# ScalarE takes the two relus of a row in the order opposite to VectorE's

**Profile.** One profiled execution on the slowest core, in us unless ns is written; L12 is line 12 of the kernel. 1 busy time (PEld: TensorE's weight loads), 2 busy tenths in 40 slices (PEclk: granted clock), 3 DMA queues, 4 the chain that ended last, 5 costly groups with the idle time before them and its releaser, 6 DMA issues.

```text
span 3828.5 us, 107527 instructions
## 1 busy us (share of the span) xinstructions
PE 3432.3 (90%) x38156; PEld 1780.0 (46%) x38156; DVE 2521.6 (66%) x4789; ACT 2053.6 (54%) x4100; POOL 56.4 (1%) x96
## 2 busy tenths in 40 slices
PE   6988888946749999999999999999999999999998
PEld 2333333335625555545545544455444545555444
DVE  4555555515328777777777777677777777777776
ACT  4555555534525555555555555555555555555554
POOL 1000000000000000000000000000000000000000
PEclk9999999957879999999999999999999999999999
DMA  9999999947877777777777777777777776777774
GB/s 367 369 362 367 358 370 366 323 53 138 184 199 221 216 218 211 211 213 206 212 218 216 212 216 211 204 211 216 213 217 210 220 214 199 216 220 216 216 222 140
DMA packets 1283928, 897.30 MB, mean 234 GB/s; under 512 B 118065, under 2 KB 1232177, under 8 KB 1250481
## 3 DMA queue, kind: packets, MB, share of 16 engines
q1 hardware_dynamic: 1280384, 887.05, 76.6%
q0 software_dynamic: 3120, 3.76, 0.3%
HBM read 584.43 MB, written 306.18 MB: 233 GB/s over the span
## 4 chain that ended last, share of the span: by engine, by line
PE 74%; DMA 12%; SPq 6%; issue 5%; DVE 2%; ACT 1%; DVEq 0%; ACTq 0%
PE ps L573 39%; PE ps L534 13%; DMA arena<-in_x_dram 11%; PE ps L594 8%; PE ps L417 7%; PE ps L551 6%; SPq L291 1%; SPq L307 1%; SPq L256 1%; PE ps L506 1%; SPq L325 1%; SPq L268 1%; PE ps L489 1%; DMA row_spectra<-arena 1%; DVE arena L935 1%
## 5 line engine op out<-in xcount | busy, mean ns | idle before, releaser
L573 PE MATMUL ps<-arena,conv_w 64*64 64x512 f32 x12288 | 1563.5, 610 | 105.3 <-issue 105.2
L696 ACT ACTIVATE arena<-ps,bias 128x512 f32<-128x512 f32 x1024 | 686.7, 687 | 1191.6 <-DVE arena L935 1189.3
L935 DVE SCALAR_TENSOR_TENSOR arena<-ps,neg_bias,arena 128x512 f32<-128x512 f32 x1022 | 720.5, 747 | 667.3 <-PE ps L573 667.3
L573 PEld LDWEIGHTS ps<-arena,conv_w 64*64 64x64 f32 x12288 | 718.6, 135 | 844.3 <-issue 783.2
L948 DVE TENSOR_TENSOR arena<-ps,arena 128x512 f32<-128x512 f32 x1024 | 657.5, 684 | 27.9 <-PE ps L594 17.3
L534 PE MATMUL ps<-arena,tables 64*64 64x512 f32 x4096 | 562.0, 619 | 40.1 <-DVE arena L927 37.5
L417 PE MATMUL ps<-arena,tables 128*64 128x512 f32 x2048 | 491.1, 633 | 110.3 <-DMA arena<-in_x_dram 110.2
L650 ACT ACTIVATE arena<-arena 128x512 f32<-128x512 f32 x640 | 409.8, 644 | 323.2 <-DMA arena<-in_x_dram 317.2
L594 PEld LDWEIGHTS ps<-tables,arena 64*128 64x128 f32 x8192 | 336.3, 139 | 432.2 <-issue 432.1
L712 ACT ACTIVATE arena<-ps,norm 128x256 f32<-128x256 f32 x1024 | 492.4, 568 | 2.8 <-PE ps L551 2.8
L594 PE MATMUL ps<-tables,arena 64*128 64x64 f32 x8192 | 449.6, 229 | 2.6 <-issue 2.0
(11 more groups left out here) (70 smaller groups left out, 1003.2 us busy)
## 6 DMA issues: line engine op xcount, KB each, us to landing
arena<-in_x_dram SPq DMA_DIRECT2D x256, 1024.0 KB, 8.9
arena<-in_x_dram SPq DMA_DIRECT2D x1024, 256.0 KB, 4.3
out_dram<-arena SPq DMA_DIRECT2D x512, 256.0 KB, 3.0
out_dram<-arena SPq DMA_DIRECT2D x1024, 128.0 KB, 2.3
row_spectra<-arena SPq DMA_DIRECT2D x16, 2048.0 KB, 22.3
arena<-row_spectra SPq DMA_DIRECT2D x128, 256.0 KB, 3.2
arena<-in_L_conv_W_dram SPq DMA_DIRECT2D x32, 128.0 KB, 4.4
arena<-modes_out SPq DMA_DIRECT2D x32, 128.0 KB, 4.1
```

Of the source, the lines that this page charges most:

```text
L573: last = nc.tensor.matmul(ps[4 + g][to:to + 64, :], conv[rows, m, :], moving(g, m)[rows], start=(m == 0), stop=(m == 2))
L696: nc.scalar.activation(r[g][t_slot % 2], ps[4 + g][:, :], ACT.Relu, bias=bias[:, 0:1]).then_inc(r_done, 1)
L935: nc.vector.scalar_tensor_tensor(u[g][:, :, :, 1:P + 1], ps[4 + g][:, :].rearrange("p (a q j) -> p a q j", a=2, q=2), neg_bias[:, 0:1], gx ...
```

**Starting point.**

| | before |
|---|---|
| median of 3 runs | 3824.83 us (3814.97 to 3835.05) |
| the profiled execution | 3830.4 us, span 3828.5 us |
| TensorE (PE) busy | 3432.3 us, 90% |
| VectorE (DVE) busy | 2521.6 us, 66% |
| ScalarE (ACT) busy | 2053.6 us, 54% |
| mean granted TensorE clock | 0.943 |
| convolution L573, share of the chain that ended last | 39% |
| relu L696, 1024 of them | 687 ns each |
| next_u L935, 1022 of them | 747 ns each |

**Task.**

```python
def reference(x, L0_conv_W, L1_conv_w, L1_conv_b):       # x: (8, 512, 512, 32), float32
    # layer 0: group norm, then a spectral convolution over 32 x 32 low modes
    x = x + irfft2(pad(einsum('bxyc,xycd->bxyd', rfft2(_gn(x))[:, :32, :32], W)))
    # layer 1: group norm, then a recurrence over the 512 rows
    #   step(carry, row): u = row + carry; r = relu(conv_row(u) + b); return r, r
    #   conv_row: 5 taps along the 512 columns, 32 channels to 32 channels
    x = x + scan(step, 0, rows(_gn(x)))
    return x
```

**Modification.** ScalarE takes the relu of group 1 first, as soon as its convolution is done, and that of group 0 second, after VectorE's `next_u` of group 0. VectorE's `next_u` of group 1 waits for the relu of group 1. `r_done` now counts group 1 before group 0, so the next convolution waits at its start until both relus are done, and its second wait goes. `transpose_r` of group 0 waits for both relus of its row, that of group 1 for the first. The instructions that compute are the same in number and size.

```diff
 def convolve(t):
     pe.wait_ge(u_done, 2 * t + 1)
-    wait(pe, r_done, 2 * t - 1)
+    wait(pe, r_done, 2 * t)
     for m in range(3):
         for g in range(G):
             if m == 0 and g == 1:
                 pe.wait_ge(u_done, 2 * t + 2)
-                wait(pe, r_done, 2 * t)
...
 def transpose_r(t, t_slot, g):
-    pe.wait_ge(r_done, 2 * t + g + 1)
+    pe.wait_ge(r_done, 2 * t + 2 - g)
...
 def relu(t, t_slot, g):
-    if isinstance(t, int) and t == H - 1:
-        act.wait_ge(conv_done, 2 * t + g + 1)
-    else:
-
-        act.wait_ge(u_done, 2 * t + g + 3)
+    act.wait_ge(conv_done, 2 * t + g + 1)
+
+    if g == 0 and not (isinstance(t, int) and t == H - 1):
+        act.wait_ge(u_done, 2 * t + 3)
     wait(act, rt_done, t - 1)
...
     t = STEPS * it + s
+    relu(t, s, 1)
     relu(t, s, 0)
-    relu(t, s, 1)
...
 def next_u(t, s, g):
     slot, row = (s + 1) // 4, (s + 1) % 4
     dve.wait_ge(conv_done, 2 * t + g + 1)
+    if g == 1:
+        dve.wait_ge(r_done, 2 * t + 1)
```

**Effect.** Run time went down by 1.5%.

The kernel after takes 3765.71 us (median of 4 runs, 3764.46 to 3780.47) and the kernel before 3828.57 us beside it: ratio 0.9849, 95% interval 0.9812 to 0.9887. It is 1.5% faster, some 62 us. The forecast was 3840 us.

A forecast was written before the change was run, and what follows sets the result against it. TensorE was taken to set the row loop's pace at about 4.86 us a step; the wait removed and the wait added nearly cancel, with a small miss: 3825 + 15 = 3840 us, range 3795 to 3890.

The forecast's parts named there:

- the other side: Row loop: relu 1 held up group 1's product by about 0.1 us in many steps; 50 us less, 3775 us.
- the small chance: Whole kernel: faster by over 0.5%, given chance 0.2, against 0.42 within 0.5% and 0.38 slower.
- the removal of TensorE's wait for relu 1 within the convolution: Row loop: the wait at X+2.24 (X: start of next_u 0) goes; about as little slack, nearly cancels the new wait.
- a small miss of the new wait: Start of the next convolution: waiting there for both relus costs some 0.03 us in part of the steps, 15 us.
- group 1 to be 0.43 us behind group 0: Convolution: group 1 done 0.43 us after group 0, from load-group spacing, so relu 1 starts at next_u 0's start plus 0.43.
- the miss at the start: Next convolution: weight load some 0.25 us later, just inside the step; a miss of 0.05 to 0.1 us costs 25 to 50.
- 4.86 us as what TensorE needs: Row loop: TensorE sets the pace, a step taking about 4.86 us from one step's transposes to the next.
- no wait of TensorE is recorded within a round of the loop: Row loop: only the "issue" wait at the unrolled loop's turn is recorded, 42.7 us in 1000, so TensorE sets the pace.
- The cost of moving TensorE's wait to the convolution's start: Next convolution: waiting for both relus, it loads at X+1.9 in place of X+1.63 (X: start of next_u 0).
- the delay of next_u 1: VectorE: next_u 1 follows relu 1 and ends 0.54 us later, out of the 1.05 us that VectorE idles.

The follow-up runs named there:

- the six kernels: The kernel before (3828.57 us), the kernel after (3765.71 us), and four edits of them run beside the kernel before: 3921.14, 3907.91, 3766.86 and 3736.97 us.

**Why the prediction was wrong.**

The forecast was 3840 us and slightly slower; the kernel after took 3765.71 us against 3828.57 us. The prediction named the right mechanism for the other side (the relu of group 1 holding up that group's products) and gave it the small chance. Below, relu 1 is ScalarE's relu of group 1, next_u 1 VectorE's input of the next row for group 1, and a step is the time from one convolution's first product to the next one's. The 449 steps are those away from the turns, where the 16 unrolled steps start over.

**The main cause.** Before, relu 1 ended too late for the next convolution. It waited behind next_u 0 and relu 0, and ended 4.93 us after its own convolution's start, while TensorE could begin the next one at 4.74 us. That held up group 1's products by about 0.3 us in 242 of the 449 steps, mostly every second one, and the mean step was 4.919 us. After the change relu 1 starts with next_u 0, the pair ends at 4.27 us, and the mean step is 4.748 us. Over the 449 steps that is 76.6 us; turns of the loop and the part ahead of it, 12.4 us longer, take some back.

Two things show it. In the kernel before, the held products begin 0.10 us after the end of relu 1, in step after step. And with the old order and the old waits, but relu 1 taking only half of its columns so that it ended 0.21 us earlier, the kernel took 3766.86 us against 3813.68 us. The new order without the early start gains nothing: with relu 1 held back until next_u 0 was done the kernel took 3907.91 us. That edit makes next_u 1 late as well (5.16 us after the convolution's start in place of 4.40), so it does not price the relu alone.

**The step that failed.** The prediction put the removal of TensorE's wait for relu 1 within the convolution at nothing: that wait was said to have "about as little slack" as the new one at the start. It was worth 0.17 us a step, 76.6 us. And the prediction added 0.03 us a step for a small miss of the new wait, 15 us; after the change 411 of the 449 steps are as short as TensorE's own work (4.74 us). Both terms rest on one error.

**The error: when group 1's convolution is done, and when it is due.** The prediction took group 1 to be 0.43 us behind group 0, from the spacing of the weight-load groups, so that relu 1 could start only 0.43 us after next_u 0 and the pair end 1.78 us after it. But four products stand behind each load group: two of group 0 and two of group 1. They sit on different 64 x 64 quarters of the array and run together; the trace of before has all four begun within 0.32 us of the convolution's start, and in a step without a hold group 1's first product begins 13 ns after group 0's. The two groups' signals that they are done come 0.06 us apart there (0.33 us in the median of the held steps of before). So relu 1 starts 0.05 us after next_u 0 (2416.76 and 2416.71) and the pair ends 1.47 us after next_u 0 began. The Trainium skill, page "TensorE: Matmul & The Clock Gate", section "Part 3: Packing small matmuls — row/col tiling", says that small matmuls at separate tile positions run at the same time in one array. By that rule the four start together, and the trace agrees: x4 in one narrow window.

**What it hid before.** With group 1's first products placed 0.43 us behind group 0's, relu 1 seemed to have time until then. In truth they are due at the convolution's start. Relu 1 ended 0.19 us too late for that (4.93 - 4.74), the signal took 0.10 us more, and they were held up by 0.29 us. The long convolution then gave the next one time enough, which is why the loss came in about every second step and not in all.

**How near the miss at the start is.** The pair now ends 0.47 us before the next convolution begins (4.74 - 4.27), but not all of that is to spare, as the weights are loaded ahead of the products (0.40 us in the step shown above). In 29 of the 449 steps of the kernel after the pair ends only 0.25 to 0.30 us before; there group 1's products begin 0.08 us behind group 0's and the convolution takes 2.88 us in place of 2.76. From 0.40 us on nothing is lost. With 0.10 us, as in the old order with both waits at the start, it takes 3.04 us. So the room is some 0.1 to 0.2 us, an estimate from these steps; the prediction, which let the products follow 0.1 us behind the first weights, left the loading of group 1's out.

**The length of a step.** The prediction took 4.86 us as what TensorE needs, from one pair of transposes. That step already held a delay: the bare one is 4.74 us, and after the change 411 of those 449 steps take 4.76 us at most, against 162 before.

**A wait that is not recorded as one.** The prediction noted that no wait of TensorE is recorded within a round of the loop, and read it as no wait. Group 0's products kept the engine busy while group 1's were held, so the profile of before shows TensorE busy 5.00 of 5.00 us over a step that lost 0.4 us. On the page the loss shows only afterwards, as 85.8 us less busy time for the same instructions. The Trainium skill, page "Perfetto Trace Analysis", section "Identifying the Most-Contended Engine", says that matmul busy share is not a good measure of how close TensorE is to its limit. Here the trace agrees: 90% busy before and 89% after, with a step 0.17 us shorter.

**What held.** The cost of moving TensorE's wait to the convolution's start is real: with that part alone the kernel took 3921.14 us against 3813.68 us, 5.087 us a step. That run has the new place of the wait in the old order. The early relu pays for it. VectorE did absorb the later next_u 1: the two take 1.60 us in place of 1.41 and the idle time before them is 0.68 us in place of 1.05. The prediction put the delay of next_u 1 at 0.54 us; it is 0.19 us (it ends 4.40 us after the convolution's start, before 4.21), as relu 1 starts earlier than was thought.

**Why the order was crossed and the waits not simply left out.** In the old order, with the wait of relu 0 for next_u 0 left out, both engines would read the bank of group 0 at once; that was not tried on the chip. The Trainium skill, page "PSUM — Partial Sum Buffer", section "PSUM bank collisions raise a hardware error", says that two engines that read one bank in the same partitions at the same time collide and mostly get wrong data. No run here shows it. The crossed order keeps ScalarE on one bank and VectorE on the other, so it needs no such overlap.

**What to carry to other kernels.**

Where two engines must both read two buffers, one at a time each, let them start on different ones: the second reader can then start with the first and not one operation later, and the buffers come free that much sooner (here 0.66 us of a 4.74 us step). Before pricing such a change, find out from narrow windows which products really run together, and measure the length of many steps, not one. Steps that alternate between two lengths at a full clock can mean, as here, a wait that pays itself off every second time, even where the engine counts as busy throughout. And a wait moved to the front of a group of products must end early enough for the weights to be loaded ahead, not only for the first product.

**What the runs showed of the hardware.**

At 29 of the 31 places where the 16 unrolled steps start over, TensorE of the kernel after idles 3.1 to 5.2 us; in the 3 us behind 26 of them its granted clock is below full. The timeline and the windows (us; PE, PEld, DVE, ACT, POOL busy; granted clock; DMA) of that kernel at one such turn and within a round:

```profile
2446.32 4.50 PE L572 MATMUL ps<-arena,conv_w 64*64 64x512 f32 x24 [3.80 <-issue]
```

```profile
2446.00:2450.00 4.00, 3.68 (x20) 2.36 (x24) 0.00 (x0) 0.00 (x0) 0.00 (x0) 0.57 0.91 248
2458.00:2462.00 4.00, 4.00 (x64) 1.98 (x58) 3.23 (x7) 2.46 (x5) 0.00 (x0) 1.00 0.80 237
```

The granted clock is 0.57, mostly the lower of its two levels (1.2 of 2.4 GHz), and the convolution takes 4.50 us in place of 2.76. The steps around the turns took 451 to 488 us in the six kernels, a spread of 36 us, over half of the 64.4 us between the spans before and after. The same happened ahead of the row loop. In the kernel after TensorE idled 14.85 us there and then had a granted clock of 0.50 from 1127 to 1142 us. The kernel before idled 15.26 us at the same place and had 0.56 from 1122 to 1126 us, then 1.00. The first convolution of the kernel after began 8.0 us later, though no instruction ahead of it differs; 5.3 us of that were there already when the idle time ended (1127.68 and 1122.39 us), and their cause is not shown. A comparison of single profiles of these kernels is therefore best made on the steps between the turns.
